# Self attention of layer 0: one small score and weighing product per head and batch entry, with compact scores

### Which function is being tuned?

```python
def _L0_attn_ref(resid_stream, ..., W_q, W_k, W_v, W_o, b_q, b_k, b_v, b_o, ln_w, ln_b):
    x = _layernorm(resid_stream, ln_w, ln_b)
    q = jnp.einsum('bsd,hde->bshe', x, W_q) + b_q
    k = jnp.einsum('bsd,hde->bshe', x, W_k) + b_k
    v = jnp.einsum('bsd,hde->bshe', x, W_v) + b_v
    scores = jnp.einsum('bqhe,bkhe->bhqk', q, k) * D_HEAD ** (-0.5)
    scores = jnp.where(causal, scores, -jnp.inf)
    pattern = jax.nn.softmax(scores, axis=-1)
    z = jnp.einsum('bhqk,bkhe->bqhe', pattern, v)
    return jnp.einsum('bqhe,hed->bqd', z, W_o) + b_o

x = x + _L0_xattn_ref(_layernorm(x), ctx_512, ctx_512, ...)
x = x + _L0_attn_ref(_layernorm(x), ...)
x = x + _L0_ffn_ref(_layernorm(x), ...)
...
```

### Which lines change?

The scores of a tile are computed by 64 products, one for each pair of head and batch entry, with 64 partitions of weights and moving data (one head), 32 output partitions and 32 columns. They are stored compactly, without the pairs of rows of different batch entries. The keys are kept once, with no zeros, so a key copy covers 128 partitions. The mask is one instruction in place of four, and so is the transposition. The weighing is 64 products with 32 partitions of weights (the rows of one batch entry), 64 output partitions and 32 columns. Its results go into one PSUM bank per batch entry, from which ScalarE gathers them. The clearing of the key and transposed buffers is dropped. TensorE's loop over the tiles becomes straight-line code, and the other engines keep theirs.

```diff
@@ -654,7 +654,7 @@
 
 
     sem = lambda n: cx.enter_context(nc.semaphore(f"{name}_{n}"))
-    names = ("zeroed", "xb_ready", "proj_mm", "q_copied", "k_copied", "v_copied", "scored", "masked",
+    names = ("xb_ready", "proj_mm", "q_copied", "k_copied", "v_copied", "scored", "masked",
              "max_ready", "shifted", "exp_done", "sum_ready", "rsum_ready", "probs_ready", "p_transposed",
              "z_mm", "z_copied", "out_mm", "x_updated", "xts_ready")
     s = {n: sem(n) for n in names}
@@ -666,19 +666,24 @@
         ps = lambda n, sh: mem.enter_context(nc.psum_tensor(f"{name}_{n}", sh, F32))
         wqkv, wo, bqk, bv, bo = (W[n] for n in ("wqkv", "wo", "bqk", "bv", "bo"))
         QT = [sb(f"q{n}", [P, HC, P]) for n in range(2)]
-        KE = [sb(f"k{n}", [P, HC, 2, P]) for n in range(2)]
+        KT = [sb(f"k{n}", [P, HC, P]) for n in range(2)]
         V = [sb(f"v{n}", [P, HE]) for n in range(2)]
-        sm = sb("sm", [P, E_H, S])
-        pr = sb("pr", [P, E_H, S])
-        PT = sb("pT", [P, E_H, P])
+
+        sm = sb("sm", [P, 2, HC, S])
+        pr = sb("pr", [P, 2, HC, S])
+        PT = sb("pT", [P, 2, HC, S])
         nmax, sums, rsum = sb("nmax", [P, E_H]), sb("sums", [P, E_H]), sb("rsum", [P, E_H])
         table = sb("table", [P, 1])
-        zT = sb("zT", [P, HC, P])
+        zT = sb("zT", [P, HC, BT, S])
         xts = sb("xts", [P, P])
         pj = [ps(f"pj{n}", [P, 512]) for n in range(2)]
-        sc = ps("sc", [P, E_H, P])
-        z = ps("z", [P, HC, P])
+
+        sc = ps("sc", [P, 2, 512])
+
+        z = ps("z", [P, BT, 512])
+        out_ps = z[:, 0, HC * S:HC * S + P]
         block = mem.enter_context(nc.Block())
+        flat = lambda a: a[:, :, :, :].rearrange("p r c k -> p (r c) k")
         heads = lambda a: a[:, :].unsqueeze(2).broadcast_to([P, E_H, S])
         quads = [slice(S * b, S * b + S) for b in range(BT)]
 
@@ -703,7 +708,7 @@
                 elif m < 4:
                     pe.wait_ge(s["q_copied"], HC * t + 4 * (m - 1))
                 else:
-                    pe.wait_ge(s["k_copied"], 4 * t + 2 * (m - 3))
+                    pe.wait_ge(s["k_copied"], 2 * t + m - 3)
                 if m < 4:
                     xt = at_cols(XNT, t, P)
                     for c in range(4):
@@ -718,28 +723,35 @@
                 last.then_inc(s["proj_mm"], 1)
 
             def score(t, p):
+
                 pe.wait_ge(s["q_copied"], HC * t + HC)
-                pe.wait_ge(s["k_copied"], 4 * t + 4)
-                wait(pe, s["masked"], BT * t)
+                pe.wait_ge(s["k_copied"], 2 * t + 2)
+                wait(pe, s["masked"], t)
                 for c in range(HC):
-                    last = nc.tensor.matmul(sc[:, 2 * c:2 * c + 2, :], QT[p][:, c, :], KE[p][:, c, :, :],
-                                            start=True, stop=True)
+                    for h in range(2):
+                        r = slice(E_D * h, E_D * h + E_D)
+                        for q in quads:
+                            last = nc.tensor.matmul(sc[q, h, S * c:S * c + S], QT[p][r, c, q], KT[p][r, c, q],
+                                                    start=True, stop=True)
                 last.then_inc(s["scored"], 1)
 
             def weigh(t, p):
-                pe.wait_ge(s["p_transposed"], BT * t + BT)
+
+                pe.wait_ge(s["p_transposed"], t + 1)
                 pe.wait_ge(s["v_copied"], 2 * t + 2)
                 wait(pe, s["x_updated"], t)
-                for h in range(E_H):
-                    r = slice(E_D * (h % 2), E_D * (h % 2) + E_D)
-                    last = nc.tensor.matmul(z[r, h // 2, :], V[p][:, E_D * h:E_D * h + E_D], PT[:, h, :],
-                                            start=True, stop=True)
+                for c in range(HC):
+                    for h in range(2):
+                        e = E_D * (2 * c + h)
+                        for b, k in enumerate(quads):
+                            last = nc.tensor.matmul(z[E_D * h:E_D * h + E_D, b, S * c:S * c + S], V[p][k, e:e + E_D],
+                                                    PT[k, h, c, :], start=True, stop=True)
                 last.then_inc(s["z_mm"], 1)
 
             def output(t):
                 pe.wait_ge(s["z_copied"], t + 1)
                 for c in range(HC):
-                    last = nc.tensor.matmul(z[:, 0, :], zT[:, c, :], wo[:, c, :], start=(c == 0), stop=(c == HC - 1))
+                    last = nc.tensor.matmul(out_ps, zT[:, c, :, :], wo[:, c, :], start=(c == 0), stop=(c == HC - 1))
                 last.then_inc(s["out_mm"], 1)
 
             def tile(t, p, first, last):
@@ -756,7 +768,8 @@
                     output(t - 1)
             for m in range(NPR):
                 project(0, m)
-            tiles(pe, tile)
+            for t in range(T):
+                tile(t, t % 2, t == 0, t == T - 1)
             weigh(T - 1, 1)
             output(T - 1)
 
@@ -767,18 +780,13 @@
                                     ALU.add).then_inc(s["xb_ready"], 1)
 
             def key_copies(t, p):
-
-                if isinstance(t, int) and t < 2:
-                    dve.wait_ge(s["zeroed"], 3)
                 wait(dve, s["scored"], t - 1)
                 for m in range(2):
                     dve.wait_ge(s["proj_mm"], NPR * t + m + 3)
-                    for h in range(2):
-                        r = slice(E_D * h, E_D * h + E_D)
-                        nc.vector.tensor_tensor(
-                            KE[p][r, 4 * m:4 * m + 4, h, :], pj[m][r, :].rearrange("p (c n) -> p c n", c=4),
-                            bqk[r, 1, 4 * m:4 * m + 4].unsqueeze(2).broadcast_to([E_D, 4, P]),
-                            ALU.add).then_inc(s["k_copied"], 1)
+                    nc.vector.tensor_tensor(
+                        KT[p][:, 4 * m:4 * m + 4, :], pj[m][:, :].rearrange("p (c n) -> p c n", c=4),
+                        bqk[:, 1, 4 * m:4 * m + 4].unsqueeze(2).broadcast_to([P, 4, P]),
+                        ALU.add).then_inc(s["k_copied"], 1)
 
             def value_copies(t, p):
                 wait(dve, s["z_mm"], t - 1)
@@ -790,7 +798,7 @@
             def update(t):
                 dve.wait_ge(s["out_mm"], t + 1)
                 dve.wait_ge(s["xb_ready"], 1)
-                nc.vector.tensor_tensor(at_tile(X, t), z[:, 0, :], at_tile(X, t), ALU.add).then_inc(s["x_updated"], 1)
+                nc.vector.tensor_tensor(at_tile(X, t), out_ps, at_tile(X, t), ALU.add).then_inc(s["x_updated"], 1)
 
             key_copies(0, 0)
             value_copies(0, 0)
@@ -799,25 +807,23 @@
                 dve.wait_ge(s["scored"], t + 1)
                 wait(dve, s["exp_done"], t)
                 wait(dve, s["x_updated"], t - 1)
-                for b, r in enumerate(quads):
-                    nc.vector.scalar_tensor_tensor(sm[r, :, :], sc[r, :, S * b:S * b + S], E_D ** -0.5,
-                                                   con["causal"][r, :, :], ALU.mult, ALU.add).then_inc(s["masked"], 1)
-                dve.wait_ge(s["masked"], BT * t + BT)
-                nc.vector.tensor_reduce(nmax[:, :], sm[:, :, :], AX.X, ALU.max).then_inc(s["max_ready"], 1)
+                nc.vector.scalar_tensor_tensor(
+                    sm[:, :, :, :].rearrange("p r c k -> p r (c k)"), sc[:, :, 0:HC * S], E_D ** -0.5,
+                    con["causal"].rearrange("p (r c) k -> p r (c k)", r=2), ALU.mult, ALU.add).then_inc(s["masked"], 1)
+                dve.wait_ge(s["masked"], t + 1)
+                nc.vector.tensor_reduce(nmax[:, :], flat(sm), AX.X, ALU.max).then_inc(s["max_ready"], 1)
                 if not last:
                     key_copies(t + 1, 1 - p)
                 dve.wait_ge(s["exp_done"], t + 1)
-                nc.vector.reduce_sum(sums[:, :], pr[:, :, :], AX.X).then_inc(s["sum_ready"], 1)
+                nc.vector.reduce_sum(sums[:, :], flat(pr), AX.X).then_inc(s["sum_ready"], 1)
                 dve.wait_ge(s["sum_ready"], t + 1)
                 nc.vector.reciprocal(rsum[:, :], sums[:, :]).then_inc(s["rsum_ready"], 1)
                 if not last:
                     value_copies(t + 1, 1 - p)
-                if isinstance(t, int) and t == 0:
-                    dve.wait_ge(s["zeroed"], 3)
                 dve.wait_ge(s["probs_ready"], t + 1)
                 wait(dve, s["z_mm"], t)
-                for b, r in enumerate(quads):
-                    nc.vector.transpose(PT[r, :, S * b:S * b + S], pr[r, :, :]).then_inc(s["p_transposed"], 1)
+                nc.vector.transpose(PT[:, :, :, :].rearrange("p r c k -> p (r c k)"),
+                                    pr[:, :, :, :].rearrange("p r c k -> p (r c k)")).then_inc(s["p_transposed"], 1)
                 if not (isinstance(t, int) and t < 2):
                     norms.take(nc, X, t - 2)
                 if not first:
@@ -830,18 +836,13 @@
 
         @block.gpsimd
         def _(pool):
-            for n, a in enumerate((KE[0], KE[1])):
```

(16 more changed lines are left out.)

### Where does the old version spend its time?

How to read it: one execution, slowest core, us unless ns; L and a number is a source line. 1 busy time by engine, 2 the same in 40 slices (tenths; PEclk the granted TensorE clock), 3 DMA queues, 4 the chain that set the end, 5 groups by cost and what they waited for, 6 DMA issues and landing times. The chain is left out here.

```text
span 1197.8 us, 38794 instructions
## 1 busy us (share of the span) xinstructions
PE 973.7 (81%) x13804; PEld 830.2 (69%) x13805; DVE 850.5 (71%) x1875; ACT 635.5 (53%) x2008; POOL 651.2 (54%) x702
## 2 busy tenths in 40 slices
PE   3799999987799999969698589999999744529983
PEld 2677778776688888855498378877887533519872
DVE  6678787777788888865364768878888756375544
ACT  2788888986323322314241378888888521304330
POOL 4888888884211111112474388888888223017773
PEclk9899999999899999987799699999999767559997
DMA  7110111100300000001012511110110000101124
GB/s 231 37 37 21 35 35 35 35 18 3 158 1 1 0 0 0 0 1 36 13 50 70 213 38 39 36 35 25 28 35 19 3 1 0 36 7 47 50 48 131
DMA packets 24375, 48.15 MB, mean 40 GB/s; under 512 B 4656, under 2 KB 16432, under 8 KB 23664
## 3 DMA queue, kind: packets, MB, share of 16 engines
q1 hardware_dynamic: 20336, 39.08, 11.0%
q0 software_dynamic: 3968, 8.13, 2.7%
HBM read 39.99 MB, written 7.21 MB: 39 GB/s over the span
## 5 line engine op out<-in xcount | busy, mean ns | idle before, releaser
L428 ACT ACTIVATE x_probs<-x_sc,x_nmax 128x257 f32<-128x257 f32 x512 | 236.0, 474 | 66.4 <-DVE x_nmax L495 63.8
L572 PE MATMUL x_sc<-x_kt,x_qbd 128*128 128x257 f32 x1024 | 252.1, 390 | 4.1 <-ACT x_probs L428 2.6
L503 DVE STREAM_TRANSPOSE x_probsT<-x_probs 128x512 f32<-128x512 f32 x256 | 179.5, 701 | 83.1 <-ACT x_probs L428 80.0
L572 PEld LDWEIGHTS x_sc<-x_kt,x_qbd 128*128 128x128 f32 x1024 | 179.1, 191 | 38.9 <-ACT x_probs L428 13.9
L495 DVE TENSOR_REDUCE x_nmax<-x_sc 128x2 f32<-128x514 f32 x256 | 164.7, 673 | 22.0 <-PE x_sc L572 21.2
L307 POOL TENSOR_TENSOR x_qbd<-x_qt,consts 128x512 f32<-128x512 f32 x128 | 136.1, 1063 | 43.5 <-DVE x_qt L449 11.4
L408 ACT COPY cross_vb<-x_vs 32x512 f32<-32x512 f32 x192 | 117.3, 611 | 3.2
L591 PE MATMUL x_oacc<-x_probsT,cross_vb 128*32 128x32 f32 x8192 | 98.0, 199 | 11.7 <-DVE x_probsT L503 10.8
L428 ACT ACTIVATION_READ_ACCUMULATOR x_probs<-x_sc,x_nmax 128x1 f32 x512 | 103.8, 203 | 0.0
L558 PE MATMUL x_pj<-cross_ctx_hl,cross_whi 128*128 128x258 f32 x256 | 81.7, 340 | 25.9 <-POOL cross_ctx_hl L204 23.9
L1190 POOL DMA_INDIRECT f_rows<-inbox,source x62 | 62.9, 1014 | 70.2 <-POOLq L926 48.4
(11 more groups left out here) (219 smaller groups left out, 2059.5 us busy)
## 6 DMA issues: line engine op xcount, KB each, us to landing
cross_ctx_raw<-in_ctx SPq DMA_DIRECT2D x64, 258.0 KB, 3.8
w<-in_f_w SPq DMA_DIRECT2D x1, 3456.0 KB, 13.0
w<-in_f_w SPq DMA_DIRECT2D x1, 3072.0 KB, 10.1
inbox<-rows SPq DMA_DIRECT2D x2, 1024.0 KB, 5.1
rows<-f_outbox SPq DMA_DIRECT2D x8, 256.0 KB, 4.3
w<-in_f_w SPq DMA_DIRECT2D x1, 1728.0 KB, 18.7
a_wqkv<-in_a_wqkv SPq DMA_DIRECT2D x1, 1536.0 KB, 8.9
w<-in_f_w SPq DMA_DIRECT2D x1, 1536.0 KB, 13.3
```

The costliest lines, as they stand in the source:

```text
L428: nc.scalar.activation(probs[q][:, j, :], sc[j // 2][:, j % 2, 0:KV], ACT.Exp, bias=nmax[q][:, j:j + 1], accum_out=sums[q][:, j:j + 1]).th ...
L503: nc.vector.transpose(probsT[q][:, 2 * h:2 * h + 2, :], probs[q][:, 2 * h:2 * h + 2, 0:256]).then_inc(s["p_transposed"], 1)
L572: last = nc.tensor.matmul(sc[j // 2][:, j % 2, 0:KV], qbd[p][:, b, G * j:G * (j + 1), :], KT[p][:, b, 0:KV], start=True, stop=True)
```

### How long did it take before?

| what | value |
|---|---|
| time, median of 3 runs (lowest to highest) | 1192.41 us (1190.66 to 1194.68) |
| the profiled execution's span | 1197.8 us |
| busy over the whole span: PE, DVE, ACT, POOL | 973.7, 850.5, 635.5, 651.2 us |
| layer-0 self attention in the trace | about 307 to 536 us |
| PE busy in 400:520 us (120 us of that stage) | 116.92 us |
| DVE, ACT, POOL busy in the same stretch | 104.60, 35.85, 18.86 us |
| granted TensorE clock there | 1.00 |

### Faster or slower?

Faster: a run takes 3.4% less time than it did.

The changed kernel takes 1155.55 us (median of 4 runs, 1153.47 to 1156.91). The kernel before, timed beside it, takes 1193.55 us (1190.66 to 1198.26). The ratio is 0.9659, with a 95% interval of 0.9621 to 0.9696. The two profiled executions are 1197.8 and 1155.0 us long, 42.8 us apart.

What follows compares the result with a forecast made beforehand. TensorE was taken to bound the stage: 2.55 us a tile times 16, about 41 us, plus 4 at the end and under 1 at the start, sum 46, less about 6 in reserve, gave 1152 us, range 1138 to 1180.

Steps and rivals of the forecast that it cites:

- TensorE bounds the stage: In the changed stage, PE is busy 117 of 120 us; VectorE has about 1.2 us slack a tile, so relieving it alone pays nothing.
- The price of a small product: Scores and weighing on TensorE: 128 records of 32 columns each, about 1.5 us per group, saving 2.55 us a tile.
- The rival that was priced at 1235 us: Weighing: 64-column weights in one column half load in line, 7 us instead of 2; slower had chance 0.05.
- VectorE doesn't take over: Masking, key copies and transposes shrink from 12 VectorE instructions to 4; load falls from about 12 to 6.5 us a tile.
- The ends of the stage: One mask and one transposition in place of four each give 4 us once at the end; cleared buffers under 1 at the start.
- The reserve of 6 us: About 6 us kept back from the gain for stalls between small groups and for the unrolled, straight-line TensorE program.

### Why was the prediction right?

The forecast was 1152 us (1138 to 1180), 40 us less than before; 1155.55 us were measured, 38.0 us less.

**The main cause.** TensorE was the limit of this stage, with its groups back to back and a tile every 13.36 us. The change takes 2.23 us from the scores and 0.48 us from the weighing, and gives 0.19 us back. The tile takes 10.84 us, and over the stage that is most of 43.8 us. VectorE's instructions had to shrink with it, or more than half of this would have been lost. The new products are cheap because neighbours in the instruction order lie in different parts of the array and run side by side. With the same products sorted so that neighbours share their rows and columns, the kernel took 1318.94 us. The scores of a tile went from 1.29 to 3.54 us and the weighing from 1.48 to 7.87 us, its second half at half the granted clock.

**TensorE bounds the stage: right.** With TensorE's groups shortened the tile followed by 2.52 us. In the changed kernel TensorE is busy 143.66 of 150 us and VectorE 82.98. That VectorE's cut alone would have brought nothing was also forecast, and no run shows it.

**The price of a small product: right in kind.** The estimate took the cross attention's 64 small records in 0.76 us, so 1.5 us for 128. The scores took 1.29 us and the weighing 1.48 us. The two groups gained 2.23 + 0.48 = 2.71 us a tile where 2.55 were forecast, and 0.19 us were lost beside the scores, for which the forecast held back its reserve. That 2.55 and the tile's 2.52 us lie so near each other is therefore partly luck. The estimate assumed that row groups overlap as column groups do, which no row before showed. It was tested by changing the order alone:

| order of the products | score record | weighing record |
|---|---|---|
| one position | 28 ns | 46 ns |
| only rows change | 15 ns (2 groups) | 15 ns (4 groups) |
| only columns change | 10 ns (4 groups) | 23 ns (2 halves) |
| both, as in the change | 10 ns | 12 ns |

These are group times divided by 128; the 46 and 23 ns are from the part of the weighing that ran at the full granted clock (83 records in 3.80 us, 88 in 2.00 us). A record gets cheaper with the number of positions in turn, down to about 10 ns. The scores reach that with their four column groups and gain nothing from the second row group. The weighing has only two column halves and needs its four row groups. The rival that was priced at 1235 us, 64-column weights of one column half loading one after the other, would have made the weighing 7 us; with four row groups in turn inside one column half it took 1.94 us. Each row group also writes its own PSUM bank here, so the rows' share could in part be the banks'; no run tells them apart. The Trainium skill ("TensorE: Matmul & The Clock Gate", Part 3, The mechanism) says that weight loads overlap running products only when the row group differs. If the loads set the pace, the scores that change only the column group would by that rule stay at the 28 ns of one position. They fell to 10 ns a record with one row group, so the rule does not hold for them. The same page of the Trainium skill (Wait — 56ns, not 53.3ns?) puts a floor of about 25 ns under the distance of two products. The trace differs there too: 64 score products, two records each, take 1.29 us, or 10 ns a record and 20 ns a product.

**VectorE doesn't take over: right, and it needed its own cut.** The forecast was a fall of VectorE's load from about 12 to 6.5 us a tile; the traces give 11.6 (104.60 of 120 us) and 6.0 (82.98 of 150 us). With only VectorE's instructions cut as before, twelve in place of four for mask, key copies and transposition, the tile took 12.13 us and the kernel 1179.03 us. 24 us of the 44 us in the stage were given back. Before, VectorE's masks waited 1.2 us a tile for the scores (20.0 us over 16 tiles), and with VectorE's work as before the tile came down by just about that, 13.36 to 12.13 us. The forecast had VectorE's fall in its sum, but didn't say that more than half of the gain hangs on it.

**The two parts.** With the small scores and the old weighing the stage took 191.1 us, so the scores and what goes with them on VectorE bring 38.0 of 43.8 us. The small weighing without the small scores was not run.

**The ends of the stage: 5 us forecast, 8.1 measured, of which part was counted elsewhere.** The prediction multiplied 2.55 us by 16 and added 4 us at the end and under 1 us at the start. The trace shows 35.7 us over the 15 steps between the first and the last scores, 5.9 us after and 2.25 us before, so the two sums are near each other (46 forecast, 43.8 measured). The start was sized too low: the key copies begin 1.2 us sooner, since they no longer wait for the cleared buffers, and two of them in place of four save another 1 us. At the end the forecast 4 us from one mask and one transposition are there (2.15 + 2.19 us). The last scores bring 2.3 us besides, and the last weighing 1.8 us; before, it ran at a granted clock of 0.58. But 2.3 us are lost again, because the last weighing starts 3.1 us after its transposition in place of 0.8, at 488.73 us:

```profile
484.92 0.71 DVE L825 STREAM_TRANSPOSE a_pT<-a_pr 128x512 f32<-128x512 f32 x1 [1.16 <-POOL a_pr L845]
...
488.29 0.29 DVE L801 TENSOR_TENSOR x<-a_z,x 128x128 f32<-128x128 f32 x1 [2.49 <-PE a_z L754]
```

It waits for the update of x, and this one for an output product that a stop had put off and that ran at half the clock. The next rows show both.

**The reserve of 6 us: it was needed, and about 8 us went.** It was held back for stalls between the small groups and for the straight-line program. The first took 0.19 us a tile, 3 us in all, at the two borders of the small scores. The Trainium skill ("TensorEngine Tiling (Array Packing)", Key Properties) says that a change of the tiling mode drains TensorE. The trace agrees: from the last output record to the first score record it is 0.21 us where it was 0.11 us, and as much is lost behind the scores. The borders of the weighing, whose products were smaller than their neighbours before too, are no longer than they were. The rest went in stops in which TensorE waits for nothing that the profile shows. These are three of them, with the output product behind the last:

```profile
353.76 0.31 PE L747 MATMUL a_z<-a_pT,a_v 32*64 32x32 f32 x6 [1.02 <-issue]
...
458.15 1.60 PE L716 MATMUL a_pj<-xnt,a_wqkv 128*128 128x128 f32 x12 [0.71 <-issue]
...
479.44 0.43 PE L747 MATMUL a_z<-a_pT,a_v 32*64 32x32 f32 x24
...
481.75 1.63 PE L747 MATMUL a_z<-a_pT,a_v 32*64 32x32 f32 x104 [1.87 <-issue]
...
484.47 3.79 PE L754 MATMUL a_z<-a_wo,a_zT 128*128 128x128 f32 x16 [1.10 <-ACT a_zT L875]
```

And the stretch behind the last stop:

```profile
484.00:488.30 4.30, 3.79 (x16) 3.49 (x16) 0.89 (x3) 0.42 (x1) 0.89 (x1) 0.50 0.00 0
```

Four of the 15 steps take 12.12, 11.81, 11.46 and 11.09 us in place of 10.84, 3.1 us in all. The last stop, of 1.87 us, is followed by an output product at a granted clock of 0.50 (3.79 us in place of 1.95), and these two cost the 2.3 us at the end. The stops keep their place in the program. The one before the last 6 records of a weighing stands in the same tile, before the same 6 records, in the kernel with only the row groups in turn (0.77 us) and in the one with VectorE's work put back (1.26 us). With all small products in one position, the same number of instructions but the slowest order, the stage has no such stop. Nor has the kernel before with straight-line TensorE code, and its time did not change (ratio 0.9998, interval 0.9984 to 1.0013). All this would fit a wait for the code of a long program, but no run shows that it is one.

**The total.** A measured time is about 1.9 us above its profile's span (1156.91 us and 1155.0 us for the changed kernel). So the profile before, with a span of 1197.8 us, stands for an estimated 1199.7 us, above the 1190.66 to 1198.26 us of the timed executions. That accounts for most of the distance between the profiles' 42.8 us and the medians' 38.0 us.
